# Mixture-of-experts block of a two-layer transformer: slots counted per batch, results sent back per tile, expert weights split once

**Trace summary.** How to read it: one execution, slowest core, us unless ns; L and a number is a source line. 1 busy time by engine, 2 the same in 40 slices (tenths; PEclk the granted TensorE clock), 3 DMA queues, 4 the chain that set the end, 5 groups by cost and what they waited for, 6 DMA issues and landing times. The chain is left out here.

```text
span 2059.1 us, 48502 instructions
## 1 busy us (share of the span) xinstructions
PE 1773.7 (86%) x17988; PEld 1355.9 (66%) x17988; DVE 1462.1 (71%) x3885; ACT 1017.5 (49%) x2106; POOL 715.0 (35%) x827
## 2 busy tenths in 40 slices
PE   7999995788979999999999999898592899989950
PEld 4666664677756666666666666676482788878840
DVE  5777776677736888888888888479762677757751
ACT  5566662566644555555545454465260455545420
POOL 1111110111101232232222222576367355427876
PEclk9999997899988999999999999899796899999975
DMA  3100000000000000000100000600111455535642
GB/s 140 32 20 31 25 16 1 1 1 0 1 21 2 0 0 0 0 0 11 32 20 31 30 21 1 226 1 1 44 44 57 128 163 164 159 111 174 196 120 70
DMA packets 65696, 107.98 MB, mean 52 GB/s; under 512 B 8880, under 2 KB 25648, under 8 KB 65328
## 3 DMA queue, kind: packets, MB, share of 16 engines
q1 hardware_dynamic: 57392, 88.69, 13.9%
q0 software_dynamic: 8192, 17.84, 2.8%
HBM read 71.70 MB, written 34.80 MB: 52 GB/s over the span
## 5 line engine op out<-in xcount | busy, mean ns | idle before, releaser
L499 DVE TENSOR_REDUCE mx<-ps 128x8 f32<-128x512 f32 x384 | 262.2, 683 | 161.6 <-PE ps L698 161.5
L402 ACT ACTIVATE ex<-ps 128x512 f32<-128x512 f32 x384 | 230.1, 599 | 262.9 <-PE ps L719 260.9
L719 PE MATMUL ps<-pack,sh 128*128 128x128 f32 x1536 | 250.9, 286 | 30.7 <-DVE sh L501 29.9
L501 DVE TENSOR_TENSOR sh<-ps,mx 128x512 f32<-128x512 f32 x384 | 265.5, 692 | 13.2
L735 PEld LDWEIGHTS ps<-vblk,ex 128*64 128x64 f32 x6144 | 212.9, 139 | 65.5 <-issue 65.5
L735 PE MATMUL ps<-vblk,ex 128*64 128x32 f32 x6144 | 255.8, 227 | 0.0
L719 PEld LDWEIGHTS ps<-pack,sh 128*128 128x128 f32 x1536 | 169.1, 142 | 122.9 <-issue 63.3
L1327 ACT ACTIVATE late_hT<-ps 128x512 f32<-128x512 f32 x184 | 110.2, 599 | 235.9 <-PE ps L1443 235.8
L698 PE MATMUL ps<-kblk,qd 32*64 32x256 f32 x3072 | 206.2, 384 | 1.7 <-issue 1.6
L369 ACT ACTIVATE kblk<-ps,bkm,pack 128x512 f32<-128x512 f32 x192 | 139.0, 783 | 20.5 <-PE ps L663 20.5
L698 PEld LDWEIGHTS ps<-kblk,qd 32*64 32x64 f32 x3072 | 108.3, 134 | 53.4 <-issue 8.5
(11 more groups left out here) (296 smaller groups left out, 3871.2 us busy)
## 6 DMA issues: line engine op xcount, KB each, us to landing
late_rows<-sent SPq DMA_DIRECT2D x38, 288.0 KB, 2.8
late_raw<-in_gate SPq DMA_DIRECT2D x38, 256.0 KB, 2.8
late_raw<-in_up SPq DMA_DIRECT2D x38, 256.0 KB, 3.2
late_down<-in_down SPq DMA_DIRECT2D x38, 256.0 KB, 3.5
done<-late_yb SPq DMA_DIRECT2D x38, 256.0 KB, 3.9
ctxT<-in_ctx SPq DMA_DIRECT2D x32, 256.0 KB, 2.8
sent<-late_rows SPq DMA_DIRECT2D x1, 6624.0 KB, 20.4
sent<-late_rows SPq DMA_DIRECT2D x1, 4320.0 KB, 30.8
```

The costliest lines, as they stand in the source:

```text
L402: nc.scalar.activation(ex[:, u % 2], UB[u % 4].rearrange("p (c n) -> p c n", n=P), ACT.Exp).then_inc(e_ready, 1)
L499: nc.vector.tensor_reduce(mx[:, u % 2], sc, AX.X, ALU.max).then_inc(max_done, 1)
L501: nc.vector.tensor_tensor(sh[:, u % 4].rearrange("p (h k) -> p h k", k=S), sc, mx[:, u % 2].unsqueeze(2).broadcast_to((P, HH, S)), ALU.sub ...
L719: last = nc.tensor.transpose(UB[u % 4][:, c * P:(c + 1) * P], sh[:, u % 4, c * P:(c + 1) * P], ident)
```

**Old kernel.**

| what | value |
|---|---|
| time, median of 3 runs | 2063.27 us (2057.56 to 2063.59) |
| profiled execution: its own time, and its span | 2060.96 us, 2059.1 us |
| PE busy | 1773.7 us (86%) |
| DVE busy | 1462.1 us (71%) |
| ACT busy | 1017.5 us (49%) |
| POOL busy | 715.0 us (35%) |
| mean granted TensorE clock | 0.939 of full speed |
| HBM read, written | 71.70 MB, 34.80 MB |

**Reference program.**

```python
h = jax.nn.relu(_linear(x, ff_w1, ff_b1))
ff = _linear(h, ff_w2, ff_b2)
x = _layernorm(x + ff, g3, b3)          # (x - mean) / (std + EPS) * gamma + beta
...
emask = jnp.repeat(gmask, EPG, axis=1)  # 2 of 4 groups of 4 experts, by score
topk_idx = jax.lax.top_k(masked, K)[1]  # 4 experts among them
tw = tw / (tw.sum(-1, keepdims=True) + 1e-20)
tw = tw * SCALE
...
h = jnp.einsum('td,edf->etf', x, gate_w)
u = jnp.einsum('td,edf->etf', x, up_w)
y = jnp.einsum('etf,efd->etd', jax.nn.silu(h) * u, down_w)
routed = jnp.einsum('etd,te->td', y, combine)
sh = jax.nn.silu(x @ sh_gate_w) * (x @ sh_up_w) @ sh_down_w
return routed + sh
```

**Patch.** Relu stage: the bias of the second matmul is added by a matmul of three bf16 parts; VectorE does the norm with fused operations and adds to x itself, GpSimd keeps the power and adds the last bias to x ahead of time. Routing runs in steps 6 to 14. Every expert group has its own range of slots, as long as the chunk's token count; slots are counted after each of four batches, and sending begins in step 9 of the relu stage. A cleared slot now carries a spare address, and more slots are cleared (41 and 25 blocks of 512 rows of 148 values, where it was 23 and 15 of 144). The gate and up weights of the four expert groups are split once in relu steps 1 to 4, stored in HBM, and loaded per tile as 1 MB of finished parts. Each row carries the address of its result: four indirect DMAs per tile write the results back in token order, and a token group reads them with one plain DMA. In the choice stage, the first group's norm, transposes, logits and exponential are moved into the last step of the first attention, and two clearings move from VectorE to GpSimd. The number of tiles and the TensorE products per tile stay.

```diff
+            def next_rows(part):
+                if part == 0:
+                    for t in range(8):
...
+                if part == 1:
+                    dve.wait_ge(n_stats_done, 1)
+                    for t in range(8):
...
+                if part == 2:
+                    dve.wait_ge(n_rstd_done, 1)
...
+                        last = nc.vector.tensor_scalar(n_xn[:, t, :], x_res[:, t, :], n_mv[:, t, 0:1], n_rstd[:, t:t + 1],
+                                                       ALU.subtract, ALU.mult)
+                    last.then_inc(n_xn_ready, 1)
...
             def step(g, s, first, of, before, after):
...
                 for v in range(UNITS):
...
+                    if begun and not after and v in (0, 1, 3):
+                        next_rows((v + 1) // 2)
...
+            def next_turn(h):
+                pe.wait_ge(n_xn_ready, 1)
...
+                    last = nc.tensor.transpose(PREP[:, t * P:(t + 1) * P], n_xn[:, 4 * h + t, :], ident)
...
+            def next_logits():
+                pe.wait_ge(n_copied, 2)
+                for q in range(4):
...
+            def query_scales():
+                pe.wait_ge(qscale_diag, 2)
+                pe.wait_ge(n_exp_done, 1)
+                for f in (0, 1):
+                    last = nc.tensor.matmul(PREP[:, 0:S], setup["ones"][0:32, :], setup["diag"][0:32, f, :],
+                                            start=f == 0, stop=f == 1)
...
-RW = D + E
+WG = GE + 1
+RW = D + EG * WG
...
+CAP = [(hi - lo) * TOK for lo, hi in CHUNKS]
+SLOTS = [EG * cap + TOK for cap in CAP]
...
-ROUTE_A, ROUTE_B = (7, 8, 9, 10), (11, 12, 13, 14)
...
-REST_AT, ROUTE_D_AT, COUNT1_AT, FIRST_SPLIT = 4, 8, 13, 8
...
-SENDS0, SENDS1, FETCHES = 3, 3, 6
-SLOTS1, SEND1_AT, FETCH_AT = 1, 2, FROM[1] + 2
...
+ROUTE = {6: (0, (0, 1, 2, 3)), 7: (0, (4, 5)), 8: (0, (6, 7)), 10: (1, (0, 1, 2, 3)), 11: (1, (4, 5)), 12: (1, (6, 7)),
+         13: (2, (0, 1, 2, 3)), 14: (2, (4, 5, 6, 7))}
+COUNT_AT, PLACE_AT = {8: 0, 12: 1, 15: 2}, {8: 0, 12: 1, 15: 2}
...
+REST_AT, ROUTE_D_AT, COUNT_D_AT = 1, 5, 10
...
+SEND_AT, SENDS_R, SENDS0, SENDS1 = 9, 4, 3, 3
+BACK_AT = FROM[1] + 2
...
+            def load_raw(c):
+                if c >= 2:
+                    sp.wait_ge(w_split, c - 1)
+                experts = slice(SH + GE * c, SH + GE * c + GE)
+                for i, array in enumerate((gate_in, up_in)):
+                    sp.dma_start(raw[:, c % 2, i], array[:, experts, :]).then_inc(raw_loaded[c % 2], 16)
...
+            def clear_slots(c):
                 sp.dma_start(sent[c].rearrange("(n p t) w -> p n (t w)", p=P, t=TILES),
-                             rows[:, 0].rearrange("p t w -> p (t w)").unsqueeze(1).broadcast_to((P, n, TILES * RW))
-                             ).then_inc(zeroed, 16)
...
+            def store_parts(c):
+                sp.wait_ge(w_split, c + 1)
+                sp.dma_start(parts[c].rearrange("p (a e n) -> p a e n", a=4, e=GE), wbuf[:, c % 2].bitcast(F32)
+                             ).then_inc(parts_stored[c % 2], 16)
...
+            def load_weights(tile):
+                if tile >= WB:
+                    sp.wait_ge(u_ready, jobs(NG + tile - WB + 1))
+                table_of(tile)
...
+                sp.dma_start(wbuf[:, tile % WB].bitcast(F32), parts[bass.ds(e, 1)].rearrange("g p (a e n) -> p (g a) e n", a=4, e=GE)
...
+            def load_back(g):
+                if g in (CHUNKS[0][0], CHUNKS[1][0]):
+                    last = FROM[1] - 1 if g == 0 else NTT - 1
+                    for i in range(AB):
+                        sp.wait_ge(returned[i], uses(last, i, AB, 16 * TILES))
+                if g >= BB:
+                    sp.wait_ge(both_added, g - BB + 1)
+                sp.dma_start(back[g % BB], done[2 * TOK * g:2 * TOK * (g + 1), :].rearrange("(t p j) d -> p t j d", p=P, j=2)
...
+            load_raw(0)
+            load_raw(1)
+            sp.wait_ge(dump_set, 1)
+            clear_slots(0)
+            for c in range(EG):
+                store_parts(c)
+                if c + 2 < EG:
+                    load_raw(c + 2)
+            clear_slots(1)
...
+            for g in range(lo, lo + BB):
+                load_back(g)
+            for g in range(lo, hi):
+                if g + BB < hi:
+                    load_back(g + BB)
                 store_rows(g)
...
-            def relu_step(g):
...
+            def biased_x(g):
+                xs = rows_of(x_res, g)
+                nc.gpsimd.tensor_tensor(xs, xs, across(C["b3"], TILES), ALU.add).then_inc(x_biased, 1)
+            def root(g):
                 pool.wait_ge(r_moments, nth(g))
                 nc.gpsimd.tensor_tensor(sd[:, :], r_mv[:, :, 1], C["half"][:, 0:TILES], ALU.pow).then_inc(root_done, 1)
...
-                if g + 1 < NG:
-                    biased_rows(g + 1)
-                pool.wait_ge(z_done, nth(g))
-                nc.gpsimd.tensor_tensor(zg[:, :, :], z[:, :, :], across(C["g3"], TILES), ALU.mult).then_inc(zg_done, 1)
-                pool.wait_ge(zg_done, nth(g))
-                if g >= 1:
-                    pool.wait_ge(x_done, g)
-                nc.gpsimd.tensor_tensor(zb[:, s], zg[:, :, :], across(C["b3"], TILES), ALU.add).then_inc(zb_done, 1)
-                if g >= 1:
-                    norm_power(g - 1)
...
+            def split_weights(c):
+                s = c % 2
+                pool.wait_ge(w_high, c + 2)
+                nc.gpsimd.tensor_tensor(wbuf[:, s, 1], raw[:, s, 0], wbuf[:, s, 0], ALU.subtract)
+                nc.gpsimd.tensor_tensor(wbuf[:, s, 3], raw[:, s, 1], wbuf[:, s, 2], ALU.subtract).then_inc(w_split, 1)
...
-            def fetch(first, n):
...
-                for i in range(first, first + n):
-                    g, j, t = i // (2 * TILES), i % (2 * TILES) // TILES, i % TILES
...
-                    at = g * TILES + t
-                    nc.gpsimd.indirect_dma_start(fetched[s][:, j, t, :], None, done[c],
-                                                 bass.IndirectOffsetOnAxis(slot_i[:, j, at:at + 1], 0)
-                                                 ).then_inc(fetched_here[s], 16)
...
+            def give_back(tile):
+                pool.wait_ge(weighed, GE * (tile + 1))
+                pool.wait_ge(to_ready, tile + 1)
+                for t in range(TILES):
+                    nc.gpsimd.indirect_dma_start(done, bass.IndirectOffsetOnAxis(to_i[:, tile, t:t + 1], 0),
+                                                 acc[:, tile % AB, t, :], None).then_inc(returned[tile % AB], 16)
...
+            on_way = 0
             for g in range(NG):
-                relu_step(g)
-                if g == 2:
+                root(g)
+                if g + 1 < NG:
+                    biased_x(g + 1)
+                if g == 1:
                     split_shared()
+                if 2 <= g < 2 + EG:
+                    split_weights(g - 2)
+                if g >= SEND_AT:
+                    send(0, on_way, SENDS_R)
+                    on_way += SENDS_R
+                norm_power(g)
...
                 pool.wait_ge(x_split, n + 1)
-                send(0, SENDS0 * n, SENDS0)
...
-            send(0, SENDS0 * NG, 2 * (CHUNKS[0][1] - CHUNKS[0][0]) * TILES)
-            last = 2 * TILES * CHUNKS[0][1]
+                send(0, on_way, SENDS0)
+                on_way += SENDS0
+            send(0, on_way, 2 * (CHUNKS[0][1] - CHUNKS[0][0]) * TILES)
...
-                if tile + 1 < NTT:
-                    split_weights(tile + 1)
-                if SEND1_AT <= tile < FROM[1] - 1:
-                    send(1, SENDS1 * (tile - SEND1_AT), SENDS1)
...
+                if tile >= 1:
+                    give_back(tile - 1)
+                    if tile < FROM[1]:
+                        send(1, SENDS1 * (tile - 1), SENDS1)
+            give_back(NTT - 1)
...
+            def high_weights(c):
+                s = c % 2
+                act.wait_ge(raw_loaded[s], 32 * (c // 2 + 1))
+                if c >= 2:
+                    act.wait_ge(parts_stored[s], 16)
+                nc.scalar.copy(wbuf[:, s, 0], raw[:, s, 0])
+                nc.scalar.copy(wbuf[:, s, 2], raw[:, s, 1]).then_inc(w_high, 1)
...
+                    logits(g - 3, sum(at < g for at in COUNT_AT))
                 if g >= 2:
                     pe.wait_ge(summed, g - 1)
+                if g == 0:
+                    pe.wait_ge(bias_ready, 2)
+                nc.tensor.matmul(OUTB[g % 2], ones3[:, :], bias3[:, :].unsqueeze(1).broadcast_to((96, TILES, D)),
+                                 start=True, stop=False)
...
+                if g in COUNT_AT:
+                    count(COUNT_AT[g], g - 2)
...
             def relu_step(g):
-                if g >= 1:
-                    dve.wait_ge(z_done, g)
+                fill = ROUTE.get(g)
...
-                dve.wait_ge(yb_ready, nth(g))
-                V.tensor_tensor(t1[:, :, :], OUTB[g % 2].rearrange("p (t d) -> p t d", d=D), yb[:, g % 2], ALU.add
```

(201 more changed lines are left out.)

511 lines of the change are left out of this document (275 added, 236 removed).

**Outcome.** The kernel now needs 4.5% less time.

The changed kernel takes 1968.31 us (median of 8 runs, 1961.0 to 1971.36) where the kernel before takes 2061.15 us; the ratio is 0.9547, 95% interval 0.9528 to 0.9566. The profiled execution spans 1968.7 us at a mean granted TensorE clock of 0.958 of full speed.

The account below looks back on a forecast made before the run. TensorE was taken as busiest, working without a pause in the routed stage, so only gaps around the stages counted. Gains of 102 less losses of 18 made 84 us, so 1979 us, range 1947 to 2008.

Parts of the forecast that it names:

- The tail: Behind the last expert matmul: about 75 us of almost only GpSimd-issued fetches shrink to 26 us, a gain of 49.
- The pause ahead of the routed experts: TensorE idle some 48 us while GpSimd issues sends; with sends begun in relu stage about 10 remain, a gain of 38.
- The routed stage: Routed experts: TensorE works without a pause except between the two chunks; that pause goes, a gain of 7 us.
- ScalarE's wait behind the larger clearing: Relu step 3: first clearing grows from 23 to 41 blocks, 37 us; third raw load queues behind it, loss of 10.
- The rest of the relu stage: VectorE bounds the relu stage's end; the two-pass fused norm and counting slots three times there lose 8 us.
- The choice stage: TensorE works 1.88 us of 10 there; moving the first norm ahead should give back 8 us.
- The way to a slower kernel: Routed stage: 1.8 MB per tile makes DMA the limit, 2.6 us more on 38 tiles, 2078 us; chance of slower 0.03.

**Why the prediction was right.**

The changed kernel took 0.9547 of the time of before (0.9528 to 0.9566), 92.8 us less. The main cause is that two stretches in which TensorE stood still while GpSimd issued indirect DMAs one after the other are almost gone: the tail behind the last matmul fell from 73.7 to 27.1 us, and the shared experts with the pause behind them from 133.4 to 98.8 us. That is 81 of the 90 us between the two traces. Each was brought back by undoing its cause alone: with the last six token groups fetched by 48 indirect DMAs again, 48.1 us came back and the tail was 75.9 us; with no sends in the relu stage, 30.7 us came back and the shared stage with its pause was 135.0 us.

The forecast gain was 84 us, and the traces differ by 90.4. That it came so close is in part luck: the routed stage gave 8.9 us more than forecast and the relu stage cost 4.5 us less, while the tail, the pause and the choice stage together gave 7.0 us less.

Point by point:

- The prediction counted only the gaps in which TensorE stands still, since the products per tile stay. That was right: a routed tile takes 9.55 us of TensorE before and 9.56 after.
- The tail was to shrink by 49 us and shrank by 46.6. Results written in token order let one plain DMA stand for eight indirect ones.
- The pause ahead of the routed experts was to shrink by 38 us, from 48 to 10, and its stage shrank by 34.5. TensorE's pause itself went from 40.7 to 6.2 us, so the prediction had both too long, and their difference fits better than either. The sends that were moved into the relu stage cost about 2 us at most there. The Trainium skill, Perfetto Trace Analysis, section "DMA Instruction — SWDGE (GPSIMD)", says that the profiler's end of such an instruction is the end of descriptor generation and not of the data movement. The trace agrees: the record of the last send is 0.96 us long, and the send has landed 2.37 us after its start, 1.41 us behind the end of its record.
- The routed stage was to gain 7 us, the pause between the two chunks, and gained 15.9: this term was mis-sized. That pause cost 9.3 us: two tiles took 28.4 us there instead of 19.1, with TensorE idle for 5.5 us and then, from 1830 to 1836 us, at a granted clock of 0.50 (1.2 GHz). Another 5.9 us were late tiles that the prediction did not see when it said that TensorE works there without a pause. One early tile was 2.2 us late; its cause stays open. Seven tiles near the end of the kernel before took 10.1 us each on average, as long as GpSimd needed for six fetches and two subtractions per tile (rounds of 9.9 to 10.3 us without idle time but that between issues). That GpSimd can set the pace was tried on the changed kernel: with the subtractions and casts put back into its first 23 tiles, GpSimd needed 11.29 us per tile, TensorE followed it, and the routed stage took 388.5 us instead of 368.9. So splitting the weights once is what left GpSimd the time for writing results back per tile.
- ScalarE's wait behind the larger clearing was to cost 10 us. The wait was 10.1 us, but its cost was smaller: with the weight parts queued ahead of the clearing it was 3.4 us, and the relu stage was 6.4 us shorter (4.6 to 6.8 against five traces that clear first). The Trainium skill, DMA: Bandwidth & Descriptors, section "Two DMAs through the same engine are not ordered", says that within one queue of one DMA engine descriptors start in order but are pipelined. The trace agrees in so far as the small load issued behind the clearing landed at 1334.7 us, 11.3 us after its issue and behind the clearing, which landed at 1330.2; queued ahead of the clearing it landed 5.4 us after its issue.
- The rest of the relu stage was to cost 8 us more: with the wait mostly gone the stage still took 179.6 us against 172.5, 7.1 more. VectorE is busy 9 of 10 us there to its end, as the prediction had it. Which of its additions makes up the 7 us was not tried alone.
- The choice stage was to give back 8 us. The two traces differ by 6.9 us up to the relu stage, and the medians by 6.4 us when the old order of the norm, the transposes and the exponential was put back, with intervals that overlap. The mechanism is not as clean as it was forecast. The time from the end of the first attention to the choice stage's first slot transposes fell from 22.5 to 11.3 us in every trace, but in the changed trace the first attention, which now holds the moved work, ended 9.3 us later (345.6 for 336.3 us). The clock has a large part in that: in another execution of the same code, in which the granted clock from 330 to 340 us was 1.00 (2.4 GHz) and not 0.50 (1.2 GHz), it ended at 338.9 us.
- The way to a slower kernel was DMA as the limit of the routed stage. It did not come: in a dense stretch of 20 us DMA was busy 0.87 of the time at 282 GB/s, and the tiles kept 9.56 us.

**What to carry to other kernels.**

Price an engine that issues many small indirect DMAs by the distance between their starts, and not by its busy time: here they start 1.26 us apart, of which the profile counts 0.96 as busy. A GpSimd that set the pace of the routed tiles was busy only 16.6 of 20 us. Look for stretches in which the busiest engine stands still while another issues, and move the issue under earlier work, or order the data so that one plain DMA does. A large store that nobody waits for soon can still delay the small loads queued behind it (here a 256 KB load behind 12.1 MB landed 11.3 us after its issue, and 5.4 us when it went first), so put the loads first.

**What the runs showed of the hardware.**

The same code of the first attention ran a part of its last step at either clock. Below are the stretches of the changed kernel, and then those of the kernel with the weight parts ahead of the clearing, which is the same up to the relu stage (stretch, length, busy us of PE, PEld, DVE, ACT and POOL, clock, DMA share, GB/s):

```profile
320.00:330.00 10.00, 7.96 (x102) 5.98 (x100) 8.17 (x19) 3.28 (x6) 1.65 (x1) 0.86 0.01 2
330.00:340.00 10.00, 10.00 (x90) 6.81 (x88) 3.69 (x7) 2.27 (x4) 0.00 (x0) 0.50 0.01 2
```

```profile
320.00:330.00 10.00, 9.14 (x121) 6.75 (x118) 8.45 (x21) 3.34 (x6) 1.65 (x1) 0.83 0.01 2
330.00:340.00 10.00, 8.26 (x112) 6.00 (x104) 5.38 (x12) 3.49 (x7) 0.00 (x0) 1.00 0.01 2
```

In the first the granted clock was 0.50 (1.2 GHz) from 330 to 340 us, the first attention ended at 345.6 us, and the choice stage's first gather of rows, a matmul, began at 360.8 us. In the second it was 1.00 (2.4 GHz) there, and the two came at 338.9 and 354.1 us. That is 6.7 us without a difference in the code, about as much as moving the norm ahead was worth, and the reason why differences of a few us here are read from a stage and not from a median.
